# Quantisation of the LayerNorm's rows moved beside the q, k and v projection, with the rotation a unit behind

## What was changed

The calls become one numbered list: 16 tiles of xn, then the 68 weight pieces. `lnc` keeps the statistics and a normalised bf16 copy, which is transposed for q, k and v; it no longer quantises. The first 24 calls (xn and eight pieces of w_gate) run inside `qkv`, one every second unit; the other 60 run inside `att`. For a call of xn the rows are loaded from DRAM again, and ScalarE normalises them. In step p VectorE does the head of call p and the rounding of call p-1, ScalarE the square of p-1 and the eviction of p-2, TensorE the transpose of p-2. The loads go straight into `q_v`, and the division is done in place. The rotation of unit m-1 stands in VectorE's order at unit m, its square at m+2 of ScalarE's and its norm at m+3 of TensorE's. The tables are written to DRAM in the layout that the rotation reads, by 16 stores a quarter instead of 3, and read by two loads instead of eight. The first q, k and v weights are loaded in `lnc`, and the softmax bound is worked out among the units of v.

```diff
+CALLS = [("xn", i, 0, DM) for i in range(NT)] + WPIECES
+NQ = len(CALLS)
+QH, KD = NQ, 24
...
+def call_load(P, sp, k):
+    src, i, o, w = CALLS[k]
+    if k >= 3:
+        sp.wait_ge(P.sem("q_rounded"), k - 2)
+    rows = P.d["x2_scr" if src == "xn" else src][i * 128:(i + 1) * 128, o:o + w]
+    sp.dma_start(out=call_v(P, k), in_=rows).then_inc(P.sem(f"q_in{k % 3}"), 16)
...
+def call_bank(P, k):
+    return P.bank(7 if k + 2 < KD else 6 + k % 2)
...
+def evicted_in(p):
+    if 2 <= p < KD:
+        return p - 2
+    return p - 3 if KD < p < NQ + 3 else None
...
+def step_sync(P, sp, p):
+    if p + 1 < NQ:
+        call_load(P, sp, p + 1)
+    if 4 <= p:
+        call_store(P, sp, p - 4)
...
+def xn_scalar(P, act, k):
+    act.wait_ge(P.sem(f"q_in{k % 3}"), 16 * (k // 3 + 1))
+    act.activation(call_v(P, k), call_v(P, k), Act.Identity, bias=P.t["nmr"][:, k:k + 1],
+                   scale=P.t["rstd"][:, k:k + 1]).then_inc(P.sem("q_xn"), 1)
...
+def step_vector(P, dve, p):
+    if p < NQ:
...
+        q_head(P, dve, p, call_v(P, p), CALLS[p][3])
+    if 1 <= p < NQ + 1:
+        q_round(P, dve, p - 1, CALLS[p - 1][3], sq_q(P, p - 1))
...
+def step_scalar(P, act, p):
+    if 1 <= p < NQ + 1:
+        q_square(P, act, p - 1, CALLS[p - 1][3], sq_q(P, p - 1), 2)
+    k = evicted_in(p)
+    if k is not None:
...
+        act.wait_ge(P.sem("q_turned"), k + 1)
...
+    if p + 1 < NT:
+        xn_scalar(P, act, p + 1)
...
+def step_tensor(P, pe, p):
+    if 2 <= p < NQ + 2:
+        k = p - 2
+        if 1 <= k and k <= KD:
+            pe.wait_ge(P.sem("q_evicted"), k)
+        q_turn(P, pe, k, CALLS[k][3], call_bank(P, k))
...
 def lnc_vector(P, dve):
...
+            dve.tensor_scalar(slot(P.t["xn2b"], i % 4, DM), slot(P.t["xc"], i % 8, DM), P.t["mv"][:, 2 * i:2 * i + 1],
+                              P.t["rstd"][:, i:i + 1], Alu.subtract, Alu.mult).then_inc(P.sem("lnc_normed"), 1)
...
+def qkv_steps(m):
+    return range((m * KD + 47) // 48, ((m + 1) * KD + 47) // 48)
...
 def qkv_tensor(P, pe):
     t = P.t
+    for m in range(48):
         if m < 32:
+            qk_unit(P, pe, m)
+        else:
+            v_unit(P, pe, m - 32)
+        if 4 <= m < 36:
+            qk_norms(P, pe, m - 4)
+        for p in qkv_steps(m):
+            step_tensor(P, pe, p)
...
 def qkv_scalar(P, act):
     t = P.t
+    xn_scalar(P, act, 0)
+    for m in range(48):
         if m < 32:
             act.wait_ge(P.sem("qk_mm"), m + 1)
             if m >= 2:
-                act.wait_ge(P.sem(f"rot_swapped{m % 2}"), 64 * (m // 2))
                 act.wait_ge(P.sem("rot_done"), m - 1)
             act.copy(slot(t["raw"], m % 2, HF), P.bank(2 * (m % 3), 2)).then_inc(P.sem("qk_evicted"), 1)
...
+        if 3 <= m < 35:
+            qk_square(P, act, m - 3)
+        for p in qkv_steps(m):
+            step_scalar(P, act, p)
...
 def qkv_vector(P, dve):
+    for m in range(48):
+        if 1 <= m < 33:
+            qk_rotate(P, dve, m - 1)
+        for p in qkv_steps(m):
+            step_vector(P, dve, p)
...
+def table_load(P, sp, m):
+    dc, hf = m // 4, m % 2
+    for tile, scr in (("cos_t", "cos_scr"), ("sin_t", "sin_scr")):
+        sp.dma_start(out=slot(P.t[tile], hf, HF),
+                     in_=P.d[scr][2 * dc:2 * dc + 2].rearrange("h b i t -> (h b i) t")[:, hf * HF:(hf + 1) * HF]
+                     ).then_inc(P.sem(f"rot_tab{hf}"), 16)
```

More of the change, by code:

```diff
@@ L113 @@
     ("c_scr", (16, T), BF16), ("x2_scr", (T, DM), F32), ("xq_scr", (8, 128, T), BF16),
-    ("cos_scr", (NH, 32, T), BF16), ("sin_scr", (2, NH, 32, T), BF16),
+    ("cos_scr", (NH, 2, 32, T), BF16), ("sin_scr", (NH, 2, 32, T), BF16),
     ("wg_scr", (8, 128, IF), BF16), ("wu_scr", (8, 128, IF), BF16), ("wd_scr", (22, 128, DM), BF16),
@@ L129 @@
     ("c_ls", 128, 4, F32, 11680), ("rp_sc", 128, 4, F32, 11712), ("bn6", 128, 24, F32, 11776),
-    ("mh", 64, 8, F32, 11936), ("dneg", 64, 64, BF16, 11968),
+    ("nmr", 128, 16, F32, 11872), ("mh", 64, 8, F32, 11936), ("dneg", 64, 64, BF16, 11968),
     ("xnT", 128, 8 * T, BF16, 12 * K), ("xpb", 96, T, BF16, 84 * K),
@@ L145 @@
     ("btok", 128, 256, F32, 206 * K + 512),
-    ("xn2T", 128, 8 * T, BF16, 12 * K), ("xc", 128, 8 * DM, F32, 44 * K), ("xn2b", 128, 2 * DM, BF16, 76 * K),
-    ("xq_o", 128, 2 * DM, BF16, 84 * K),
+    ("xn2T", 128, 8 * T, BF16, 12 * K), ("xc", 128, 8 * DM, F32, 44 * K), ("xn2b", 128, 4 * DM, BF16, 76 * K),
     ("q_v", 128, 3 * 1024, F32, 177 * K), ("q_sq", 128, 2 * 1024, F32, 189 * K), ("q_r", 128, 2 * 1024, BF16, 197 * K),
@@ L156 @@
     ("cos_t", 128, 2 * HF, BF16, 157 * K), ("sin_t", 128, 2 * HF, BF16, 161 * K), ("raw", 128, 2 * HF, BF16, 165 * K),
-    ("swp", 128, 2 * HF, BF16, 169 * K), ("rp1", 128, HF, BF16, 173 * K), ("sq_s", 128, HF, BF16, 175 * K),
-    ("nm", 128, 128, F32, 173 * K),
+    ("swp", 128, 2 * HF, BF16, 169 * K), ("sq_s", 128, 2 * HF, BF16, 1280), ("nm", 128, 128, F32, 5376),
     ("avT", 128, 8 * T, BF16, 12 * K), ("prob", 128, 4 * 1024, BF16, 141 * K), ("av_s", 128, 2 * 1024, F32, 149 * K),
-    ("rcp_s", 128, 512, F32, 157 * K), ("w_stage", 128, 2 * 1024, F32, 165 * K),
+    ("rcp_s", 128, 512, F32, 157 * K),
     ("wT", 128, 2 * 1024, BF16, 173 * K),
@@ L279, in tables_scalar @@
     if q >= 2:
-        act.wait_ge(P.sem(f"tab_out{q % 2}"), 48 * (q // 2))
+        act.wait_ge(P.sem(f"tab_out{q % 2}"), 256 * (q // 2))
     act.activation(slot(t["cosb"], q % 2, T), a, Act.Sin, bias=math.pi / 2, scale=-1.0).then_inc(P.sem("tab_done"), 1)
@@ L287, in tables_sync @@
     s = q % 2
-    for i, (scr, tile) in enumerate((("cos", "cosb"), ("sin1", "sinb"), ("sin0", "nsinb"))):
-        out = P.d["cos_scr"] if scr == "cos" else P.d["sin_scr"][int(scr[3])]
+    for i, (scr, tile, halves) in enumerate((("cos_scr", "cosb", (0, 1)), ("sin_scr", "sinb", (1,)),
+                                             ("sin_scr", "nsinb", (0,)))):
         sp.wait_ge(P.sem("tab_done"), 3 * q + i + 1)
-        sp.dma_start(out=out[4 * q:4 * q + 4].rearrange("h i t -> (h i) t"),
-                     in_=slot(P.t[tile], s, T)).then_inc(P.sem(f"tab_out{s}"), 16)
+        for b in halves:
+            for h in range(4):
+                sp.dma_start(out=P.d[scr][4 * q + h, b],
+                             in_=slot(P.t[tile], s, T)[32 * h:32 * h + 32, :]).then_inc(P.sem(f"tab_out{s}"), 16)
 def tt_matrix(P, e, i, acc, tmp, done):
@@ L355, in lna_sync @@
     for s in range(2):
-        sp.wait_ge(P.sem(f"tab_out{s}"), 96)
+        sp.wait_ge(P.sem(f"tab_out{s}"), 512)
     sp.wait_ge(P.sem("const_sp"), N_SP)
@@ L767, in q_round, with sq_q @@
                              Alu.add, Alu.subtract).then_inc(P.sem("q_rounded"), 1)
[L770 to L775, removed]
+def sq_q(P, k):
+    return slot(P.t["q_sq"], k % 2, 1024)
 def sq_h(P, k):
@@ L817, in xq_store @@
[L817 to L830, removed]
@@ L851, in lnc_gpsimd @@
-def lnc_gpsimd(P, pool):
[L852 to L881, removed]
@@ L884, in lnc_tensor, with call_v @@
[L884 to L908, removed]
+def call_v(P, k):
+    return slot(P.t["q_v"], k % 3, 1024)[:, 0:CALLS[k][3]]
@@ new lines, in call_load, with call_store @@
+def call_load(P, sp, k):
[4 more added lines that the diff above has]
+    sp.dma_start(out=call_v(P, k), in_=rows).then_inc(P.sem(f"q_in{k % 3}"), 16)
+def call_store(P, sp, k):
+    src, i, o, w = CALLS[k]
+    sp.wait_ge(P.sem("q_evicted"), k + 1)
+    scr = P.d["xq_scr" if src == "xn" else WSCR[src]]
+    sp.dma_start(out=scr[o // 128:(o + w) // 128].rearrange("k p m -> p k m")[:, :, i * 128:(i + 1) * 128],
+                 in_=slot(P.t["wT"], k % 2, 1024)[:, 0:w].rearrange("p (k m) -> p k m", k=w // 128)
+                 ).then_inc(P.sem(f"wT_out{k % 2}"), 16)
@@ new lines, in step_vector, with step_gpsimd @@
+def step_vector(P, dve, p):
+    if p < NQ:
+        if p < NT:
+            dve.wait_ge(P.sem("q_xn"), p + 1)
+        else:
+            dve.wait_ge(P.sem(f"q_in{p % 3}"), 16 * (p // 3 + 1))
+        q_head(P, dve, p, call_v(P, p), CALLS[p][3])
+    if 1 <= p < NQ + 1:
+        q_round(P, dve, p - 1, CALLS[p - 1][3], sq_q(P, p - 1))
+def step_gpsimd(P, pool, p):
+    if p < NQ:
+        q_norm(P, pool, p, call_v(P, p), CALLS[p][3])
+    if 1 <= p < NQ + 1:
+        q_scale_back(P, pool, p - 1, CALLS[p - 1][3])
@@ new lines, in step_scalar @@
+def step_scalar(P, act, p):
+    if 1 <= p < NQ + 1:
+        q_square(P, act, p - 1, CALLS[p - 1][3], sq_q(P, p - 1), 2)
+    k = evicted_in(p)
+    if k is not None:
+        w = CALLS[k][3]
+        act.wait_ge(P.sem("q_turned"), k + 1)
+        if k >= 2:
+            act.wait_ge(P.sem(f"wT_out{k % 2}"), 16 * (k // 2))
+        act.copy(slot(P.t["wT"], k % 2, 1024)[:, 0:w],
+                 call_bank(P, k).bitcast(BF16)[:, 0:w]).then_inc(P.sem("q_evicted"), 1)
+    if p + 1 < NT:
+        xn_scalar(P, act, p + 1)
@@ new lines, in step_tensor @@
+def step_tensor(P, pe, p):
[4 more added lines that the diff above has]
+        q_turn(P, pe, k, CALLS[k][3], call_bank(P, k))
```

(243 more changed lines are left out.)

133 lines of the change are left out of this document (3 added, 130 removed).

## What the kernel has to compute

```python
xn = _layernorm(x, axis=-1)
x = x + attn(xn, w_qkv, w_o, log_scale) + ffn(xn, w_gate, w_up, w_down)
# attn: q, k, v = xn @ w_qkv (16 heads of 64); q and k rotated by position
rx1 = x1 * cos - x2 * sin ; rx2 = x1 * sin + x2 * cos
#       causal softmax(q k^T / 8) v, then @ w_o
# ffn: every operand of its three matmuls goes through fp4_quant_dequant
def fp4_quant_dequant(x):                     # blocks of 16 along the last dim
    scale = jnp.maximum(jnp.max(jnp.abs(xb), axis=-1, keepdims=True) / 6.0, 1e-12)
    idx = jnp.searchsorted(_MID, jnp.abs(xb / scale))
    return (_GRID[idx] * jnp.sign(xb) * scale).reshape(shape)
# h = silu(xq @ wq_gate.T) * (xq @ wq_up.T); ffn = quant(h) @ wq_down.T
```

## The kernel as it stood

| what | before |
|---|---|
| median of 3 runs | 2431.44 us |
| the profiled execution's own time | 2430.48 us |
| its span (slowest core) | 2428.9 us |
| second LayerNorm, from the first load | about 847 to 983 us |
| q, k and v (v from 1180) | about 983 to 1239 us |
| attention | about 1239 to 1834 us |
| busy share of the span: TensorE, VectorE, ScalarE, GpSimd | 69%, 72%, 50%, 48% |
| VectorE's share of the chain that ended last | 23%, and 10% in its queue |

### One profiled run, no edit

The page is one execution under the profiler, slowest core; times in us unless marked ns, Lnnn a source line. Parts: engine busy times, 40 slices in busy tenths (PEclk is TensorE's granted clock), DMA queues, the critical chain, the costliest instruction groups (busy, mean ns, idle before and its releaser), DMA issues.

```text
span 2428.9 us, 33876 instructions; the slowest of 8 cores (2408.2 to 2428.9 us)
## 1 busy us (share of the span) xinstructions
PE 1666.1 (69%) x10259; PEld 788.4 (32%) x10259; DVE 1745.1 (72%) x1574; ACT 1225.9 (50%) x1770; POOL 1157.8 (48%) x561
## 2 busy tenths in 40 slices
PE   1206676666767512587777667777766999985999
PEld 0203343333434212233332222222222444462444
DVE  7859999999999789233159999988883777770111
ACT  1526666655455335233257888889982444440000
POOL 6068888888888745100024445544551555550000
PEclk8657878788787755788875787788878999997999
DMA  5313000130101032755213334343337222115342
GB/s 141 114 38 89 22 27 27 40 83 18 35 18 35 20 112 77 124 115 111 52 50 75 89 92 102 90 94 95 95 75 240 67 75 74 53 40 143 138 145 86
DMA packets 215075, 195.37 MB, mean 80 GB/s; under 512 B 113905, under 2 KB 177970, under 8 KB 214770
## 3 DMA queue, kind: packets, MB, share of 16 engines
q1 hardware_dynamic: 193122, 183.33, 26.6%
q0 software_dynamic: 20912, 8.72, 3.1%
q10 hardware_dynamic: 864, 1.15, 0.1%
HBM read 137.32 MB, written 56.16 MB: 80 GB/s over the span
## 4 chain that ended last, share of the span: by engine, by line
PE 32%; DVE 23%; issue 11%; ACT 10%; DVEq 10%; DMA 5%; POOL 4%; SPq 4%; POOLq 2%; ACTq 0%
DVE h_s L694 11%; PE ps L1316 11%; PE ps L1413 6%; ACT prob L1174 4%; DVEq L1209 3%; POOL hc_s L708 3%; PE ps L1417 2%; PE ps L1125 2%; PE ps L949 2%; DVEq L763 2%; DVEq L735 2%; SPq L1052 2%; PE ps L1103 2%; POOLq L208 1%; ACT dA_s L624 1%
## 5 line engine op out<-in xcount | busy, mean ns | idle before, releaser
L708 POOL TENSOR_TENSOR hc_s<-h_s,C_b 128x1024 bf16<-128x1024 f32 x256 | 549.6, 2147 | 114.5 <-DVE h_s L694 95.4
L1174 ACT ACTIVATE prob<-ps,shf_s 128x512 bf16<-128x512 f32 (+3 forms) x640 | 358.4, 645 | 90.2 <-PE ps L1107 43.6
L624 ACT ACTIVATE dA_s<-delta_b,w_acol 128x1024 bf16<-128x1024 bf16 x256 | 291.3, 1141 | 135.2 <-DVE h_s L694 134.1
L532 PE MATMUL ps<-diag,uT_s 128*128 128x128 bf16 x2048 | 193.8, 250 | 199.7 <-DVE h_s L694 198.2
L787 POOL TENSOR_TENSOR q_w<-q_r,q_ns 128x1024 bf16<-128x1024 bf16 (+1 forms) x132 | 245.1, 1856 | 159.2 <-DVE q_r L766 159.2
L694 DVE TENSOR_TENSOR_SCAN h_s<-dA_s,carry,ps 128x1024 f32<-128x1024 bf16 x128 | 290.3, 2325 | 6.6 <-PE ps L532 4.2
L694 DVE TENSOR_TENSOR_SCAN h_s<-dA_s,ps 128x1024 f32<-128x1024 bf16 x128 | 282.8, 2264 | 16.0 <-PE ps L532 14.4
L747 POOL TENSOR_TENSOR q_v<-w_stage,q_rs 128x1024 f32<-128x1024 f32 (+1 forms) x68 | 155.4, 2286 | 242.3 <-DVE q_rs L739 242.3
L532 PEld LDWEIGHTS ps<-diag,uT_s 128*128 128x128 bf16 x2048 | 153.4, 113 | 325.6 <-issue 322.0
L1125 PE MATMUL ps<-prob,v_s 128*64 128x512 bf16 (+3 forms) x640 | 147.2, 455 | 74.6 <-ACT av_s L1160 74.3
L540 PE MATMUL ps<-hc_s,c_identb 128*128 128x512 bf16 x512 | 188.7, 464 | 3.7 <-POOL hc_s L708 3.7
(11 more groups left out here) (140 smaller groups left out, 2825.3 us busy)
## 6 DMA issues: line engine op xcount, KB each, us to landing
w_stage<-w_gate SPq DMA_DIRECT2D x22, 512.0 KB, 4.0
w_stage<-w_up SPq DMA_DIRECT2D x22, 512.0 KB, 4.0
hq_t<-hq_scr SPq DMA_DIRECT2D x16, 704.0 KB, 4.4
hq_scr<-hT SPq DMA_DIRECT2D x80, 128.0 KB, 1.8
xa<-x SPq DMA_DIRECT2D x16, 512.0 KB, 8.8
C_b<-c_scr SPq DMA_DIRECT2D x32, 256.0 KB, 6.4
xp_s<-x SPq DMA_DIRECT2D x16, 512.0 KB, 4.0
x_scr<-xp_s SPq DMA_DIRECT2D x16, 512.0 KB, 3.2
```

What stands on the lines that cost most here:

```text
L532: mm = pe.matmul(P.ps[:, at:at + 128], slot(P.t["uT_s"], u % 2, HF)[:, j * 128:(j + 1) * 128], P.t[f"diag{u // 8}"][:, (n * 8 + j) * 128:( ...
L624: act.activation(slot(t["dA_s"], s % 3, HF), slot(t["delta_b"], u % 2, HF), Act.Exp, scale=t["w_acol"][:, dc * 16 + n:dc * 16 + n + 1]).th ...
L708: pool.tensor_tensor(slot(P.t["hc_s"], s % 5, HF), slot(P.t["h_s"], s % 3, HF), slot(P.t["C_b"], n, HF), Alu.mult).then_inc(P.sem("sc_hc"), 1)
L1174: act.activation(slot(P.t["prob"], (2 * V + hh) % 8, 512)[:, lo:512], P.bank(2 * (V % 2) + hh)[:, lo:512], Act.Exp, bias=P.t["shf_s"][:, c ...
```

## On the chip

The kernel now needs 4.2% less time.

The changed kernel takes 2328.22 us (median of 4 runs, 2324.73 to 2330.45) against the 2431.44 us of before. The ratio is 0.9576 with a 95% interval of 0.9553 to 0.9599, 4.2% faster or about 103 us.

What follows compares the result with a forecast made beforehand. VectorE was taken to pace the LayerNorm, the swap by DMA to end last in q, k and v, VectorE and ScalarE to be near nine tenths in attention; -60 - 10 + 26 - 30 = -74 us gave 2358 us (2312 to 2408).

Steps and rivals of the forecast that it cites:

- -60 for the LayerNorm: Second LayerNorm: keeping only statistics and normalising, about 56 us on VectorE, leaves 75 instead of 136 us, 60 less.
- -10 for the early weights: Start of q, k and v: first q weights load inside the LayerNorm, removing a wait of about 10 us on TensorE's row.
- +26 for q, k and v: q, k and v: 24 quantisations (170 us), 32 rotations (80 us) and some waiting make 270 instead of 244 us.
- -30 for attention: Attention: 8 of 68 calls leave, each costing 6 us where VectorE binds, about 2 where ScalarE does; about 30 less.
- The rival: q, k and v: nothing overlaps, 170 us come on top of 244; +70 us, about 2501 us; slower by over 2% 0.06.
- its first cause: q, k and v: rotation, evictions and quantisation wait on each other in each engine's order, so the 170 us add fully.
- The half clock: q, k and v: TensorE falls to the half clock seen at 1270 to 1300, helping make the total +70 us.

## Looking back

### Why the prediction was right, and what it left to luck

The forecast was 74 us, to 2358 us; 103 were measured, and the 2328 us lie inside the range of 2312 to 2408. Its terms were -60 for the LayerNorm, -10 for the early weights, +26 for q, k and v and -30 for attention. The traces show -83.4, -12.8, +18.8 and -30.8, and 6.2 us lost elsewhere.

**The main cause.** Quantising xn left the LayerNorm, where it stood in VectorE's order (83.4 us shorter for it in the traces), and it found room beside q, k and v, where VectorE had worked only 66 of 185 us. The 24 calls cost 58.7 us there and no more because the same change put the rotation a unit behind and read the tables in two loads. The kernel took 2374 us with everything but the move, about 2386 with the rotation back in its old place, 2391 with the rotation back and the tables in eight loads, and 2328 with all of it. No part gives the 103 us by itself.

**LayerNorm: right mechanism, mis-sized.** The forecast left 75 us of 136 there, with 3.5 us of VectorE a tile, and 10 us for the early weights: 70 us less. From the first load to the first q product the stretch fell from 147.9 to 51.7, 96.2 less, of which 12.8 are the early weights (with the calls put back it was 135.1). VectorE's work there is 37 us, 2.3 a tile, and four statistics followed by four normalisations leave almost no gaps; the forecast had added 1 us of gaps a tile, 16 us, that never came.

**q, k and v: right number and right reason, at the edge of a second limit.** The forecast counted VectorE, 24 calls of 7 us and 32 rotations in 80 us, and some waiting, and came to 270 us; 263.3 were measured. In the q and k units, once under way, VectorE's own order does fill the time: a call and two rotations take 11.7 us, where the forecast's terms give 12.0, and from 920.5 to 1088.7 us it waits 3.4 us for swaps. What the forecast did not price is the loop through the two raw buffers: rotation, copy on ScalarE, four issues on SyncE, the swap's landing, rotation. That loop is as long: with eight of the calls taken out, VectorE's work in the q and k units fell from 163 to 129 us and the stretch stayed (187.2 and 190.6 us), as VectorE waited for swaps instead; with the tables in eight loads its work stayed at 163 and the stretch grew by 27 us. So a count of VectorE came out because the lag and the two loads keep the loop down to VectorE's own sum, and the forecast had given no reason for that; so far it was luck. With the rotation in its old place VectorE had much the same work (170 us in the q and k units), yet q, k and v took 325.0 us, and the 24 calls cost 98.9 us there (226.1 to 325.0).

**Attention: right.** Eight calls fewer were to save 30 us; 30.8 were saved, and with the eight put back alone attention was 32.7 us longer.

**The other side.** The rival was that nothing overlaps and the calls add 170 us. It did not come, but its first cause was real: with the rotation not behind, the call stands between a rotation and the next swap, and 61.7 us of overlap are lost. The half clock did not come: the granted clock of the q and k units was 0.86 before (995 to 1180) and 0.85 after.

**What stays open.** With 16 calls beside q, k and v, eleven of them in the q and k units, these take 190.6 us instead of 146.7 without calls, though VectorE is not full; why the loop grows by 44 us was not tried. The swaps themselves land no later for it (median 3.5 us from issue to landing without calls, 3.2 with 16, 2.4 with 24); the waits of ScalarE and SyncE for the calls stand in their orders too, and the products of GpSimd beside VectorE (below) lengthen the rotation.

### What to carry to other kernels

Work is best moved from a stage in which an engine sets the pace to one in which that engine waits for a transfer. There it first fills the waits; what it costs is what it adds to the longer of two sums, the engine's own order and the loop of the transfer, and not its own length. So the order matters as much as the place: with two buffers, let the consumer of a transfer stand a unit behind, so that the moved work runs while the transfer is under way, and keep the queue that issues the transfer short. An idle share in a profile says that there is room; the chain says whether work put there will fall into it or into the loop. Where two limits lie close together the chain names only one: the engine's idle time has to be read with it.
